# One core, 64k tokens through a graph layer and a mixture of experts: merged logits and ranks, new orders of loop, head and drain, 71 blocks a pass, and W_o in fp16 parts

## The chip, the core and the metric

One NeuronCore of a Trainium2 chip runs the whole kernel in one launch. The engines are TensorE (matmuls), VectorE, ScalarE, GpSimd (POOL in the profile) and SyncE (SP, which issues DMAs here). The metric is the device time in microseconds of one execution.

## The reference

`x` holds 128 graphs of 128 nodes with 256 features (16,384 tokens). `LN` is a layer norm over the features.

```
x0 = LN(x)
h  = relu(LN((2L/lam_max - I) @ x0 @ Wc + bc)*g1 + be1)      # lam_max: largest eigenvalue of L
x1 = h + x0
o  = masked 4-head attention(x1; Wq, Wk, Wv) @ Wo + bo       # softmax in f32, mask from adj
x2 = LN(x1 + o)*g2 + be2
xg = x + LN(x2 + gelu(x2@W1 + b1)@W2 + b2)*g3 + be3
t  = LN(xg)
out = xg + t + sum over the top 2 of 8 experts e of w_e * (gelu(t@w1[e]+b1[e])@w2[e]+b2[e])
```

w_1 and w_2 are the softmax over the two largest router logits `t @ router_w.T`. Results are f32.

## The kernel before

**Head.** 25 squarings of a 128x128 matrix give lam_max. Between them the weights are loaded and split: ScalarE writes an fp16 high part of 64 x W (`split_hi`), VectorE the fp16 low part (`split_lo`). A product with such weights is three fp16 products (`PARTS`: high x high, low x high, high x low). `w_o` and `w_f2` stay f32, and an f32 matmul runs as two passes of a slower kind.

**Group pipeline.** 32 groups of 512 tokens (4 graphs) go through eight stages. Each engine runs an order of its own, written out by hand in its `tick`; `m0` is the group that enters at this tick, `m7` the one that entered seven ticks ago. `pipeline` unrolls the first 10 ticks (fill), loops over 22 and unrolls 7 more (drain). VectorE has orders of its own for fill and drain, ScalarE and POOL for the drain, the others have one `tick`. Engines meet by counting semaphores. All TensorE results go through four PSUM tensors D0 to D3 of 1024 f32 a partition, so who may write which of them, and when, is part of the order. TensorE's tick: second half of `mix_values` (m3), scores (m2), W2 (`project`, m6), W_o (m3), first half of W1 (m5), logits (m7), second half of W1, `mix_graph` (m0), V (m2), turning of the probabilities, W_c (m0), first half of `mix_values`, second turning (m2), `ranks` (m7), q and k (m1). `project` and `split_rows` differ in kind: the first is f32, the second fp16 in three parts. `transposed` copies for the fp16 operands are made by transposing DMAs on SP (x1s, x2s, tT).

POOL multiplies the exponentials by the inverse row sums (`normalise`), adds a row to the residual (`x_res`) and scatters the tokens' rows to their experts' slots in DRAM by indirect DMA. While the pipeline runs, each tick also loads and splits a 128-column piece of the experts' weights (`expert_piece`) and writes zeros over the slots' tails.

Router logits are 6 matmuls of 8 columns for each graph. A token's slot is its rank among the tokens of its expert so far, from 14 matmuls with a triangle of ones or a full matrix of ones:

```python
for j in range(T):
    for i in range(j + 1):
        pe.matmul(bank[:, j * 2 * E:(j + 1) * 2 * E],
                  ones_h[:, :] if i < j else before_h[:, :], picked[:, i],
                  start=(i == 0), stop=(i == j))
```

**Expert passes.** The slots hold the tokens by first choice, then by second choice. Two passes of NBLK = 72 blocks of 256 slots each (`moe_tick`): load, turn on TensorE, first product, gelu, second product, scaling, indirect DMA out. `two_passes` unrolls 8 blocks of each pass and loops over the rest in steps of 8 (NROW row buffers).

Of the kernel before, what the change touches and what calls it, by code (L numbers as in the profile page):

```python
# [13 lines left out]
ds = bass.ds  # L14
# [77 lines left out]
def two_passes(eng, count, depth, tick, step):  # L92

    assert count % step == 0 and depth <= step
    for k in range(2):
        for u in range(k * count, k * count + step):
            tick(Group(eng, u), None)
        with eng.Fori(k * count + step, (k + 1) * count - 1, step) as i:
            cache = {}
            for u in range(step):  # L100
                tick(Group(eng, u, i, cache), k)
    for u in range(2 * count, 2 * count + depth - 1):
        tick(Group(eng, u), None)


def build_program(nc, x, adj, Wc, bc, g1, be1, Wq, Wk, Wv, Wo, bo, g2, be2, W1, b1, W2, b2, g3, be3,
# [20 lines left out]
    NBLK = TOK // BLK + E  # L127
# [9 lines left out]
    with ctx:  # L137
# [19 lines left out]
        w_o = sb("w_o", [P, KC, D])  # L157
# [3 lines left out]
        w_rs = sb("w_rs", [P, 2, KC, E], F16)  # L161
# [29 lines left out]
        oT = sb("oT", [P, KC, GT])  # L191
# [33 lines left out]
        picked = sb("picked", [P, T, 2, E], F16)  # L225
# [33 lines left out]
        assert NBLK == (E + 1) * NROW  # L259
# [14 lines left out]
        def tiles(t):  # L274
# [6 lines left out]
              .rearrange("p (s c n) -> p s c n", s=2, c=KC) for t in (x1s, x2s)]  # L281
        xp_v = xps[:, :, :, :].rearrange("p s c (j n) -> p s c j n", j=T)
# [12 lines left out]
        eig_act = sem("eig_act")  # L295
# [4 lines left out]
        trace_done = sem("trace_done")  # L300
# [3 lines left out]
        stats_step = [sem(f"stats_step{i}") for i in range(5)]  # L304
        whitened = {i: sem(f"whitened{i}") for i in (1, 2, 3,)}
        scaled = {i: sem(f"scaled{i}") for i in (3,)}
# [21 lines left out]
        q_ready = sem("q_ready")  # L328
        k_done = sem("k_done")
        k_ready = sem("k_ready")  # L330
        v_done = sem("v_done")
        sc_done = [sem(f"sc_done{i}") for i in range(2)]
# [5 lines left out]
        pv_done = {i: sem(f"pv_done{i}") for i in (1,)}  # L338
        oT_ready = {i: sem(f"oT_ready{i}") for i in (1,)}
# [29 lines left out]
        weight_step = sem("weight_step")  # L369
        mt_loaded = [sem(f"mt_loaded{i}") for i in range(NROW)]  # L370
# [19 lines left out]
        def split_jobs():  # L390
            jobs = [(Wc.rearrange("(c p) n -> p c n", p=P), [P, KC, D], w_c[:, 0], w_c[:, 1])]
            for i, w in enumerate((Wq, Wk, Wv)):
                jobs.append((w.rearrange("(c p) n -> p c n", p=P), [P, KC, D],
                             w_qkv[:, i, 0], w_qkv[:, i, 1]))
            jobs.append((W1.rearrange("(c p) n -> p c n", p=P), [P, KC, HID], w_f1[:, 0], w_f1[:, 1]))
            jobs.append((None, [P, KC, E], w_rs[:, 0], w_rs[:, 1]))
            return jobs
# [3 lines left out]
        def staged(n):  # L401
            if n < 4:
                return stage[:, n * KC * D:(n + 1) * KC * D].rearrange("p (a b) -> p a b", a=KC)
            if n == 5:
                return w_r[:, :, :]
            return zb[:, :, :].rearrange("p j f -> p (j f)").rearrange("p (a b) -> p a b", a=KC)
# [5 lines left out]
        def _(sp):  # L412
# [14 lines left out]
            sp.dma_start(w_o[:, :, :], Wo.rearrange("(c p) n -> p c n", p=P)).then_inc(w_loaded[2], 16)  # L427
# [21 lines left out]

            def tick(u):  # L450
                m0, m1, m2, m3, m5, m6, m7 = (u.back(k) for k in (0, 1, 2, 3, 5, 6, 7))
# [3 lines left out]
                if m2.active(NG):  # L455
                    own_wait(sp, const_ready, (x1lo_ready, m2.n(1)))
                    if m3.active(NG):
                        own_wait(sp, const_ready, (v_done, m3.n(1)))
                    sp.dma_start_transpose(turned(x1s), in_line(x1r)).then_inc(x1_turned, 16)
                if m5.active(NG):  # L460
# [5 lines left out]
                if m0.active(NG):  # L466
                    at = piece_rows(m0)
                    if m1.active(NG):
                        sp.wait_ge(piece_lo, m1.n(1))
                    expert_piece(m0, at)  # L470
                if m6.active(NG):
                    row = m6.n(0, T)
                    sp.dma_start(x_res[:, :, :], x_v[:, ds(row, T), :]).then_inc(xres_loaded, 16)
# [5 lines left out]
            pipeline(sp, NG, 8, tick, 10)  # L479
# [13 lines left out]
            def moe_tick(u, k):  # L493
                b = u
                if b.active(2 * NBLK):
# [3 lines left out]
                    if b.has(NROW):  # L499
                        sp.wait_ge(y_ready, b.n(1 - NROW))  # L500
# [7 lines left out]
                if b.active(2 * NBLK) and (k == 1 or b.off >= NBLK):  # L508
                    if b.reg is None and b.off == NBLK:

                        for i in range(NY):
                            sp.wait_ge(y_scattered[i], 16 * TB * NBLK // NY)
# [15 lines left out]
        def _(pool):  # L528
# [5 lines left out]
            pool.memset(before_h[:, :], 1.0)  # L534
            pool.memset(ident[:, :], 0.0)
# [38 lines left out]
            def tick(u):  # L574
                m0, m1, m5, m6, m7 = (u.back(k) for k in (0, 1, 5, 6, 7))
                if m1.active(NG):
                    pool.wait_ge(rinv_ready[1], m1.n(1))
                    normalise(1).then_inc(prob_ready[1], 1)
                if m5.active(NG):
                    pool.wait_ge(xres_loaded, m5.n(1, 16))  # L580
                    pool.tensor_tensor(x_res[:, :, :], x_res[:, :, :], rows[:, BE3].unsqueeze(1).to_broadcast([P, T, D]), ALU.add).then_inc(xres_ready, 1)
                if m7.active(NG):
                    scatter(m7, 3)
                if m6.active(NG):
                    own_wait(pool, const_ready, (slot_ready, m6.n(1)))
                    scatter(m6, 0)
                    scatter(m6, 1)
# [3 lines left out]
                if m6.active(NG):  # L591
                    scatter(m6, 2)

            def drain_tick(u):
                m1, m5, m6, m7 = (u.back(k) for k in (1, 5, 6, 7))
                if m1.active(NG):
                    pool.wait_ge(rinv_ready[1], m1.n(1))
                    normalise(1).then_inc(prob_ready[1], 1)
                if m5.active(NG):
                    pool.wait_ge(xres_loaded, m5.n(1, 16))  # L600
                    pool.tensor_tensor(x_res[:, :, :], x_res[:, :, :], rows[:, BE3].unsqueeze(1).to_broadcast([P, T, D]), ALU.add).then_inc(xres_ready, 1)
                if m7.active(NG):
                    scatter(m7, 3)
                if m6.active(NG):
                    own_wait(pool, const_ready, (slot_ready, m6.n(1)))
                    scatter(m6, 0)
                    scatter(m6, 1)
                    scatter(m6, 2)

            pool.wait_ge(w_loaded[1], 16 * 11)  # L610
            pipeline(pool, NG, 8, tick, 10, drain=drain_tick)
# [16 lines left out]
            for i in range(NY):  # L628
                pool.wait_ge(y_scattered[i], 16 * TB * 2 * NBLK // NY)
# [3 lines left out]
        def _(act):  # L633
            act.wait_ge(eig_dve, 1)
            act.activation(sabs[:, :], S2[:, :], ACT.Abs, accum_out=tiny[:, 0:1]).then_inc(eig_act, 1)
# [30 lines left out]
            def tick(u):  # L666
                m0, m1, m2, m3, m4, m5, m6, m7, m9 = (u.back(k) for k in (0, 1, 2, 3, 4, 5, 6, 7, 9))
                if m4.active(NG):
                    act.activation(root0[:, 2], lnv[:, 2], ACT.Exp, scale=-0.5).then_inc(root_step[2], 1)
                if m5.active(NG):  # L670
                    act.activation(x2r[:, 0], x2[:, m5.par()], ACT.Copy).then_inc(x2hi_ready, 1)
                if m7.active(NG):
                    act.wait_ge(stats_step[4], m7.n(0, 3, 3))
                    act.activation(lnv[:, 4], mv[:, 4, :, 1], ACT.Ln, bias=eps[:, 0:1]).then_inc(root_step[4], 1)
                if m3.active(NG):
                    act.activation(oT[:, :, 0:256], D1[:, 0:512].rearrange("p (c n) -> p c n", c=KC), ACT.Copy)
                if m7.active(NG):
                    act.wait_ge(root_step[4], m7.n(0, 2, 1))
                    act.activation(root0[:, 4], lnv[:, 4], ACT.Exp, scale=-0.5).then_inc(root_step[4], 1)
                if m2.active(NG):  # L680
                    act.wait_ge(q_done, m2.n(1))
                    act.activation(flat(qT[:, :, :]), D2[:, :], ACT.Copy, scale=1 / WS).then_inc(q_ready, 1)
                    act.wait_ge(k_done, m2.n(1))
                    act.activation(flat(kT[:, :, :]), D3[:, :], ACT.Copy, scale=1 / WS).then_inc(k_ready, 1)
                if m3.active(NG):
                    act.wait_ge(pv_done[1], m3.n(1))
                    act.activation(oT[:, :, 256:512], D2[:, 0:512].rearrange("p (c n) -> p c n", c=KC), ACT.Copy).then_inc(oT_ready[1], 1)
# [5 lines left out]
                if m1.active(NG):  # L693
                    act.wait_ge(refine_step[1], m1.n(0, 4, 4))
                    whiten(hb, tiles(D0[:, :]), shifts[:, 1], rstd[:, 1]).then_inc(whitened[1], 1)
                if m0.active(NG, 1):
                    act.wait_ge(stats_step[0], m0.n(0, 2, 2))
                    act.activation(lnv[:, 0], mv[:, 0, :, 1], ACT.Ln, bias=eps[:, 0:1]).then_inc(root_step[0], 1)
                if m7.active(NG):
                    act.wait_ge(t_ready, m7.n(1))  # L700
                    act.activation(tr[:, 0], row_out[:, m7.par(), :, TC:ID], ACT.Copy).then_inc(trhi_ready, 1)
                if m0.active(NG, 1):
                    act.wait_ge(root_step[0], m0.n(0, 2, 1))
                    act.activation(root0[:, 0], lnv[:, 0], ACT.Exp, scale=-0.5).then_inc(root_step[0], 1)
# [1415 lines left out]
```

## Time and profile before

| | |
|---|---|
| median of 3 runs | 1876.81 us (1874.99 to 1877.84) |
| profiled execution | 1880.25 us, span 1878.5 us |
| TensorE busy | 1713.2 us (91%) |
| VectorE busy | 1613.5 us (86%) |
| ScalarE busy | 1452.0 us (77%) |
| GpSimd busy | 824.7 us (44%) |
| chain that ended last | TensorE 57%, VectorE 27%, issue 8%, ScalarE 5%, DMA 2% |

Busy shares are means over the whole span; the stages differ, and each is read by itself. A matmul's shown duration contains a tail that lies under the next one, so the time of a group of matmuls is best taken from its start to the start of the next.

### The profile page before, as it was taken

The page shows a single profiled execution, that of the slowest core. Times are in us where ns is not written, and L with a number is a line of the kernel's source. Part 1 is how long each engine was busy: PE and PEld are TensorE (multiplying, and loading weights), DVE is VectorE, ACT ScalarE, POOL GpSimd, SP SyncE. Part 2 cuts the span into 40 slices and gives each one's busy share as a digit, 9 for nine tenths or more (in the row PEclk, how much of TensorE's full clock was granted, in tenths as well). Part 3 has the DMA queues.
Part 4 walks back from the last instruction along what each step waited for, and adds up shares of the span by engine and source line. Part 5 has one row for each costly group of instructions (what it writes and reads, how often), then busy time and mean ns, then how long its engine had stood idle before and what let it go on. Part 6 is the DMA issues. An engine that isn't in the chain of part 4 may idle for free.

```text
span 1878.5 us, 45740 instructions
## 1 busy us (share of the span) xinstructions
PE 1713.2 (91%) x13222; PEld 1316.6 (70%) x13223; DVE 1613.5 (86%) x4932; ACT 1452.0 (77%) x3544; POOL 824.7 (44%) x665
## 2 busy tenths in 40 slices
PE   6498999999999999999999999987089999899996
PEld 4366777777777777777777777664067787778775
DVE  5557799999999999999999999876668888788886
ACT  2468888888988888889888888865178998666664
POOL 0011123444344434443444353445436766566675
PEclk9899999999999999999999999998589999999998
DMA  5122244444444444445434543334545555477774
GB/s 131 48 48 52 65 85 112 109 102 109 111 105 102 107 119 103 97 109 122 100 97 107 126 102 81 94 87 119 141 144 178 175 168 164 150 228 234 229 233 124
DMA packets 349755, 231.01 MB, mean 123 GB/s; under 512 B 221291, under 2 KB 332909, under 8 KB 349552
## 3 DMA queue, kind: packets, MB, share of 16 engines
q1 hardware_dynamic: 323568, 162.54, 36.2%
q0 software_dynamic: 26112, 67.55, 10.3%
q8 instruction: 37, 0.61, 0.1%
q14 instruction: 38, 0.31, 0.1%
HBM read 99.49 MB, written 84.38 MB: 98 GB/s over the span
## 4 chain that ended last, share of the span: by engine, by line
PE 57%; DVE 27%; issue 8%; ACT 5%; DMA 2%; POOL 1%; SPq 1%; DVEq 0%; ACTq 0%; POOLq 0%
PE D L1893 11%; PE D L2087 11%; PE D L2069 10%; PE D L1903 10%; DVE st L923 6%; DVE oneh L1062 3%; PE D L2055 3%; PE D L1931 3%; PE D L1946 3%; DVE shifts L1413 2%; PE D L1918 2%; DVE xps L1047 2%; DMA tT<-tr 1%; DVE hb L1392 1%; DVE mv L929 1%
## 5 line engine op out<-in xcount | busy, mean ns | idle before, releaser
L563 POOL TENSOR_TENSOR prob<-prob,rinv 128x1024 f32<-128x1024 f32 x64 | 131.4, 2054 | 603.8 <-DVE rinv L1407 295.9
L569 POOL DMA_INDIRECT choice_rows<-row_out,slot_now x256 | 284.0, 1109 | 245.2 <-DVE row_out L1535 127.1
L2087 PE MATMUL D<-m_w,prob 128*128 x1728 | 222.1, 276 | 16.7 <-issue 13.3
L1893 PE MATMUL D<-w_f,hid 128*128 128x256 f32 x1024 | 229.6, 383 | 0.0
L1893 PEld LDWEIGHTS D<-w_f,hid 128*128 128x128 f32 x1024 | 196.9, 192 | 30.4
L2087 PEld LDWEIGHTS D<-m_w,prob 128*128 128x128 f16 x1728 | 157.2, 97 | 75.7 <-issue 48.7
L620 POOL DMA_INDIRECT partial_sums<-x,idx x144 | 163.5, 1136 | 99.6 <-DVE x L1813 60.1
L620 POOL DMA_INDIRECT out_dram<-x,idx x144 | 166.7, 1157 | 81.4 <-DVE x L1813 41.2
L643 ACT ACTIVATE prob<-prob,nmx 128x128 f32<-128x128 f32 x512 | 197.6, 393 | 4.8 <-DVE nmx L1097 4.7
L880 ACT ACTIVATE prob<-D,m_b 128x256 f16<-128x256 f32 x288 | 120.8, 470 | 90.4 <-PE D L2069 90.4
L1903 PE MATMUL D<-x2s,w_f 128*128 128x512 f16 x768 | 179.0, 384 | 4.5 <-DMA x2s<-x2r 3.0
L1903 PE MATMUL D<-x1s,w_qkv 128*128 128x512 f16 x768 | 172.6, 381 | 0.0
L1802 DVE SCALAR_TENSOR_TENSOR x<-D,m_b 128x512 f32<-128x512 f32 x144 | 99.5, 691 | 42.5 <-issue 40.6
L1903 PEld LDWEIGHTS D<-x2s,w_f 128*128 128x128 f16 x768 | 73.2, 98 | 87.8 <-DVE zb L1574 5.2
L1903 PEld LDWEIGHTS D<-x1s,w_qkv 128*128 128x128 f16 x768 | 73.5, 98 | 84.5 <-issue 2.4
L880 ACT ACTIVATE hid<-D,m_b 128x256 f32<-128x256 f32 x288 | 120.9, 479 | 0.0
L1792 DVE TENSOR_TENSOR prob<-hid,prob 128x512 f16<-128x512 f32 x144 | 99.5, 691 | 22.8 <-ACT hid L880 18.7
L1893 PE MATMUL D<-w_o,oT 128*128 128x256 f32 x512 | 115.7, 379 | 0.0
L2069 PE MATMUL D<-x2s,m_w 128*128 128x256 f16 x864 | 107.4, 274 | 5.3 <-DVE x2s L1786 5.3
L2069 PE MATMUL D<-x1s,m_w 128*128 128x256 f16 x864 | 108.9, 276 | 0.1
L1893 PEld LDWEIGHTS D<-w_o,oT 128*128 128x128 f32 x512 | 97.3, 190 | 16.2
L1946 PE MATMUL D<-pT,v 128*64 128x128 f32 x1024 | 101.2, 279 | 3.3 <-ACT pT L821 2.4
(423 smaller groups left out, 4286.3 us busy)
## 6 DMA issues: line engine op xcount, KB each, us to landing
x_in<-in_x_dram SPq DMA_DIRECT2D x32, 512.0 KB, 5.3
x_res<-in_x_dram SPq DMA_DIRECT2D x32, 512.0 KB, 4.8
row_out<-choice_rows SPq DMA_DIRECT2D x36, 260.0 KB, 2.8
row_out<-choice_rows SPq DMA_DIRECT2D x36, 258.0 KB, 2.8
x<-choice_rows SPq DMA_DIRECT2D x18, 260.0 KB
x<-choice_rows SPq DMA_DIRECT2D x18, 258.0 KB
hb<-partial_sums SPq DMA_DIRECT2D x18, 256.0 KB
yb<-partial_sums SPq DMA_DIRECT2D x18, 256.0 KB, 3.7
```

The costliest lines, as they stand in the source:

```text
L563: return pool.tensor_tensor(prob[:, jj], prob[:, jj], rinv[:, jj].unsqueeze(2).to_broadcast([P, 8, P]), ALU.mult)
L569: pool.indirect_dma_start(out=slots[k], in_=row_out[:, g.par(), j, FROM[k]:FROM[k] + WIDTH[k]], in_offset=None, out_offset=bass.IndirectOf ...
L620: pool.indirect_dma_start(out=(partial, out_rows)[part], in_=y_out[b.off % NY][:, j, :], in_offset=None, out_offset=bass.IndirectOffsetOnA ...
L643: last = act.activation(prob[:, jj, i], prob[:, jj, i], ACT.Exp, bias=nmx[:, jj, i:i + 1], scale=float(1 / np.sqrt(HD)), accum_out=rsum[:, ...
L880: last = act.activation(dst[:, m, 0:BLK], D1[:, b.par() * 512 + m * BLK:b.par() * 512 + (m + 1) * BLK], ACT.Gelu, bias=m_b1[:, ds(e * KC + ...
L923: last = dve.bn_stats(st[:, k, j], src[:, j])
L1792: dve.tensor_tensor(hS[:, b.par(), 1], hid[:, 2 * b.par():2 * b.par() + 2, 0:BLK], hS[:, b.par(), 0], ALU.subtract).then_inc(mh_lo, 1)
L1893: last = pe.matmul(bank[:, j * D:(j + 1) * D], lhs[:, c, j * P:(j + 1) * P], w[:, c], start=False, stop=(j % 2 == 1 and c == chunks - 1))
L1903: last = pe.matmul(bank[:, m * GT:(m + 1) * GT], w[:, a, c, col + m * P:col + (m + 1) * P], parts[:, b, c], start=(n == 0), stop=(n == len ...
L1946: last = pe.matmul(bank[r * HD:(r + 1) * HD, col:col + P], v[:, g.par(), 2 * jj + j, h * HD:(h + 1) * HD], pT[:, r * 4 + j * 2 + m], start ...
L2069: last = pe.matmul(D1[:, b.par() * 512 + m * BLK:b.par() * 512 + (m + 1) * BLK], m_w[:, 0, a, ds(e * ES + c * D + m * P, P)], tS[b.par()][ ...
L2087: last = pe.matmul(D2[:, b.par() * 512 + j * D:b.par() * 512 + (j + 1) * D], hS[:, b.par(), p, c, j * P:(j + 1) * P], m_w[:, 1, a, ds(e * ...
```

## The change

1. W_o is staged like the other split weights (`JOBS` 6, into `yb`; high part on ScalarE after squaring 15, low part on VectorE after squaring 24). The heads' outputs `oT` are kept as an fp16 high part (ScalarE, where an f32 copy was) and a low part (VectorE, new, two operations of 512 elements a tick). W_o's product is `split_rows` with 24 fp16 matmuls; `yb` takes the factor 1/64 into the instruction that adds x1.
2. `logits` multiplies the high part of t by both parts of the router's weights in one matmul of 16 columns and the low part by the high one: 16 matmuls for a group, not 24. VectorE adds the two columns of a pair (`tensor_reduce`) where it scaled before; the factor 1/64 goes into the exponential.
3. `ranks` uses a fifth, zero column group in `picked` and wide matmuls: 5, not 14.
4. TensorE, VectorE, ScalarE, POOL and SP each get an order for fill, loop and drain. `expert_piece` belongs to m2, no longer m0. x_res' load waits for `xn_ready` of the group ahead. PSUM tensors are assigned anew.
5. NBLK becomes 71. `two_passes` unrolls 7 blocks and loops over 64.
6. Semaphores are renamed to make room (`eig_act`, `trace_done`, `q_ready` go).

```diff
-    NBLK = TOK // BLK + E
+    NBLK = (TOK + E * (BLK - 1)) // BLK
...
-        w_o = sb("w_o", [P, KC, D])
+        w_o = sb("w_o", [P, 2, KC, D], F16)
...
-        oT = sb("oT", [P, KC, GT])
+        oT = sb("oT", [P, 2, KC, GT], F16)
...
             def logits(bank):
                 for j in range(T):
-                    n = 0
-                    for a, b in PARTS:
+                    for b in range(2):
                         for c in range(KC):
-                            last = pe.matmul(bank[:, j * E:(j + 1) * E], t_v[:, b, c, j], w_rs[:, a, c],
-                                             start=(n == 0), stop=(n == len(PARTS) * KC - 1))
-                            n += 1
+                            last = pe.matmul(bank[:, j * 2 * E:(j * 2 + 2 - b) * E], t_v[:, b, c, j],
+                                             w_rs[:, c, 0:2 - b].rearrange("p a e -> p (a e)"),
+                                             start=(b == 0 and c == 0), stop=(b == 1 and c == KC - 1))
...
             def ranks(bank):
...
+                F, flags = 2 * E, picked[:, :, :, :].rearrange("p j k e -> p (j k e)")
+                pe.matmul(bank[:, 0:(T + 1) * F], before_h[:, :], flags, start=True, stop=False)
+                for i in range(1, T + 1):
+                    last = pe.matmul(bank[:, i * F:(T + 1) * F], ones_h[:, :], flags[:, 0:(T + 1 - i) * F],
+                                     start=False, stop=(i == T))
```

The new loop order of TensorE, with its waits:

```diff
+            def tick(u):
...
+                    pe.wait_ge(t_turned, m7.n(1, 16))
+                    logits(D2[:, 512:1024]).then_inc(lg_done, 1)
...
+                        pe.wait_ge(zb_ready, m6.n(0, 2, 2))
+                    split_rows(D3, w_qkv[:, 2], x1_v).then_inc(v_done, 1)
...
+                    mix_graph(D0, x0[:, m0.par()]).then_inc(xp_done, 1)
...
+                    pe.wait_ge(prob_ready[0], m2.n(1))
+                    turn_probs(D2, 0).then_inc(pT_done[0], 1)
...
+                    split_cols(D1, w_f1, 0, x2_v).then_inc(f1_done[0], 1)
...
+                    split_cols(D3, w_f1, 2 * P, x2_v).then_inc(f1_done[1], 1)
...
+                    mix_values(m2, D2[:, 512:1024], 0).then_inc(pv_done[0], 1)
...
+                    ranks(D2[:, 0:512]).then_inc(rank_done, 1)
...
+                    pe.wait_ge(xplo_ready, m0.n(1))
+                    split_rows(D0, w_c, xp_v, BIAS_C).then_inc(h_done, 1)
...
+                    turn_probs(D1, 1).then_inc(pT_done[1], 1)
...
+                    split_cols(D3, w_qkv[:, 0], 0, x1_v).then_inc(q_done, 1)
...
+                    pe.wait_ge(pT_ready[1], m2.n(0, 2, 2))
+                    mix_values(m2, D2[:, 0:512], 1).then_inc(pv_done[1], 1)
...
+                    split_cols(D1, w_qkv[:, 1], 0, x1_v).then_inc(k_done, 1)
+                    pe.wait_ge(k_ready, m1.n(1))
+                    scores(D1, 0).then_inc(sc_done[0], 1)
...
+                        pe.wait_ge(oTlo_ready[1], m2.n(1))
+                    scores(D2, 1).then_inc(sc_done[1], 1)
...
+                    project(D3, hid, w_f2, HC, BIAS_2).then_inc(f2_done, 1)
...
+                        pe.wait_ge(score_step[0], m1.n(0, 3, 1))
+                    split_rows(D1, w_o, oT_v, BIAS_O).then_inc(wo_done, 1)
```

POOL's and part of SP's:

```diff
+                if m4.active(NG):
+                    pool.wait_ge(xres_loaded, m4.n(1, 16))
+                    pool.tensor_tensor(x_res[:, :, :], x_res[:, :, :], rows[:, BE3].unsqueeze(1).to_broadcast([P, T, D]), ALU.add).then_inc(xres_ready, 1)
...
+                if m0.active(NG):
+                    pool.wait_ge(rinv_ready[0], m0.n(1))
+                    normalise(0).then_inc(prob_ready[0], 1)
+                    pool.wait_ge(rinv_ready[1], m0.n(1))
+                    normalise(1).then_inc(prob_ready[1], 1)
...
+                if m6.active(NG):
+                    row = m6.n(0, T)
+                    if m7.active(NG):
+                        sp.wait_ge(xn_ready, m7.n(0, 2, 2))
+                    sp.dma_start(x_res[:, :, :], x_v[:, ds(row, T), :]).then_inc(xres_loaded, 16)
+                if m0.active(NG, 1):
+                    row = m0.n(0, T)
+                    sp.dma_start(x_in[:, m0.par()], x_v[:, ds(row, T), :]).then_inc(x_loaded[m0.par()], 16)
+                if m2.active(NG):
+                    at = piece_rows(m2)
+                    expert_piece(m2, at)
```

VectorE's loop order, in words: aggregates of h, x_in's statistics, the roots' refinements, `oT`'s low parts, first scores' minimum and maximum, `tr`'s low part, second scores, h x g1, `zb` from `f2_done` with its statistics, `rinv` 0, x2's two multiplications, yb, `lg`, x1, top and indices, flags, x1's low part, `rinv` 1, yb's statistics, xps' low part, `m_w`'s low part, `zb` x g3, `zb` + x_res (`xn_ready`), slots, statistics of `zb`, x2's low part, h's statistics.

## Rows read from the trace of the kernel before

**Rows 1.** TensorE in order of time, fill: start, us, operation, [idle before, releaser].
```profile
92.39 3.68 PE L1884 MATMUL D<-LT,x 128*128 128x128 f32 x16 [8.09 <-ACT x L662]
...
121.90 2.68 PE L1884 MATMUL D<-LT,x 128*128 128x128 f32 x16 [2.46 <-ACT x L662]
...
144.93 0.60 PE L1878 MATMUL D<-bias_h,spread_h 128*128 128x512 f16 x2 [1.56 <-DVE prob L1088]
...
151.45 2.05 PE L1884 MATMUL D<-LT,x 128*128 128x128 f32 x16 [2.46 <-ACT x L662]
...
183.15 1.95 PE L1884 MATMUL D<-LT,x 128*128 128x128 f32 x16
```

**Rows 2.** Busy time by stretch: length, then each engine, clock, DMA share, GB/s.
```profile
121.90:151.45 29.55, 25.52 (x189) 19.53 (x189) 19.31 (x59) 21.45 (x63) 4.13 (x2) 0.94 0.21 50
183.15:220.47 37.32, 36.22 (x248) 27.09 (x246) 25.21 (x74) 29.97 (x76) 4.57 (x3) 1.00 0.29 68
637.00:674.45 37.45, 37.17 (x286) 28.03 (x285) 36.29 (x124) 33.33 (x84) 15.41 (x12) 1.00 0.44 109
```

**Rows 3.** Chain that ended last: drain's DMA, then five expert blocks.
```profile
1271.47 7.78 DMA tT<-tr
...
1337.06 6.65 DMA tT<-tr
...
1422.09 0.44 PE D L2055 x4
...
1438.39 0.44 PE D L2055 x4
```

**Rows 4.** TensorE in order of time, one tick of the loop.
```profile
643.61 0.18 PE L1964 MATMUL D<-picked,before_h 128*128 128x16 f16 x1 [0.28 <-DVE picked L1068]
...
643.98 5.34 PE L1903 MATMUL D<-x1s,w_qkv 128*128 128x512 f16 x24
...
660.53 3.62 PE L1893 MATMUL D<-w_o,oT 128*128 128x256 f32 x16
...
666.57 0.75 PE L1956 MATMUL D<-w_rs,tT 128*128 128x8 f16 x24
667.18 2.75 PE L1903 MATMUL D<-x2s,w_f 128*128 128x512 f16 x12
...
671.55 2.78 PE L1918 MATMUL D<-w_qkv,x1s 128*128 128x256 f16 x24
```

**Rows 5.** ScalarE in the same tick: the copy of k.
```profile
649.35 1.02 ACT L684 ACTIVATE kT<-D 128x1024 f32<-128x1024 f32 x1 [0.57 <-PE D L1903]
```

**Rows 6.** VectorE in the same tick.
```profile
668.65 1.86 DVE L1413 SCALAR_TENSOR_TENSOR shifts<-mv,rstd 128x4 f32<-128x4 f32 x1
...
673.66 1.22 DVE L1047 TENSOR_TENSOR xps<-D,xps 128x1024 f16<-128x1024 f32 x1
...
675.64 2.44 DVE L1062 TENSOR_TENSOR oneh<-eighth,topf 128x32 f32<-128x32 f32 x2
```

**Rows 7.** POOL in the same tick.
```profile
668.26 2.23 POOL L563 TENSOR_TENSOR prob<-prob,rinv 128x1024 f32<-128x1024 f32 x1 [13.52 <-DVE rinv L1407]
...
673.80 1.89 POOL L563 TENSOR_TENSOR prob<-prob,rinv 128x1024 f32<-128x1024 f32 x1 [0.89 <-DVE rinv L1428]
675.66 2.37 POOL L581 TENSOR_TENSOR x_res<-x_res,rows 128x1024 f32<-128x1024 f32 x1
```

**Rows 8.** Chain that ended last, fill: one pass of exponentials.
```profile
146.24 3.19 ACT prob L643 x16
```

**Rows 9.** VectorE's low parts of staged weights in the head.
```profile
L916 DVE SCALAR_TENSOR_TENSOR w_qkv<-hid,w_qkv x3: 687/687/687, 17.5 to 22.5; 128x512 f16<-128x512 f32 x3
```

**Rows 10.** DMA issues of the page: KB each, median us to landing.
```profile
x_in<-in_x_dram SPq DMA_DIRECT2D x32, 512.0 KB, 5.3
x_res<-in_x_dram SPq DMA_DIRECT2D x32, 512.0 KB, 4.8
```

More of the change, by code:

```diff
@@ L92, in two_passes @@
 def two_passes(eng, count, depth, tick, step):
-    assert count % step == 0 and depth <= step
+    peel = (count - 1) % step + 1
+    assert depth <= peel
     for k in range(2):
-        for u in range(k * count, k * count + step):
+        first = k * count + peel
+        for u in range(k * count, first):
             tick(Group(eng, u), None)
-        with eng.Fori(k * count + step, (k + 1) * count - 1, step) as i:
+        at = first % step
+        with eng.Fori(first - at, (k + 1) * count - at - 1, step) as i:
             cache = {}
-            for u in range(step):
+            for u in range(at, at + step):
                 tick(Group(eng, u, i, cache), k)
@@ L478, in _ @@
             sp.wait_ge(const_ready, 1)
-            pipeline(sp, NG, 8, tick, 10)
+            pipeline(sp, NG, 8, tick, 10, fill=fill_tick, drain=drain_tick)
             zeroed = NG + NG // 2
@@ L499, in moe_tick @@
                     if b.has(NROW):
-                        sp.wait_ge(y_ready, b.n(1 - NROW))
+                        early = b.reg is not None and k == 0 and b.off < NROW
+                        sp.wait_ge(y_ready, b.n((2 if early else 1) - NROW))
                     row = sp.value_load(blk_row[0:1, ds(b.n(), 1)], min_val=0, max_val=ROWS - BLK)
@@ L860, in _ @@
             act.wait_ge(lt_ready, 1)
-            pipeline(act, NG, 8, tick, 10, drain=drain_tick)
+            pipeline(act, NG, 8, tick, 10, fill=fill_tick, drain=drain_tick)
             act.wait_ge(table_ready, 1)
@@ L1067, in pick @@
                 for k in range(2):
-                    last = dve.tensor_tensor(picked[:, :, k], oneh[:, :, k],
+                    last = dve.tensor_tensor(picked[:, 0:T, k], oneh[:, :, k],
                                              sign[:, :].unsqueeze(1).to_broadcast([P, T, E]), ALU.mult)
@@ new lines, in tick @@
+                if m2.active(NG):
+                    dve.reciprocal(rinv[:, 1], rsum[:, 1]).then_inc(rinv_ready[1], 1)
+                if m3.active(NG):
+                    stats(m3, 2, yb, HALVES[1]).then_inc(stats_step[2], 1)
+                if m0.active(NG):
+                    dve.wait_ge(xphi_ready, m0.n(1))
+                    low(D0, xps).then_inc(xplo_ready, 1)
+                if m2.active(NG):
+                    col = m2.n(0, P)
+                    dve.scalar_tensor_tensor(out=m_w[:, :, 1, ds(col, P)], in0=piece[:, :, :], scalar=WS,
+                                                 in1=m_w[:, :, 0, ds(col, P)], op0=ALU.mult, op1=ALU.subtract).then_inc(piece_lo, 1)
@@ L1475, in tick @@
+                if m2.active(NG):
+                    col = m2.n(0, P)
+                    dve.wait_ge(piece_hi, m2.n(1))
+                    dve.scalar_tensor_tensor(out=m_w[:, :, 1, ds(col, P)], in0=piece[:, :, :], scalar=WS,
+                                                 in1=m_w[:, :, 0, ds(col, P)], op0=ALU.mult, op1=ALU.subtract).then_inc(piece_lo, 1)
                 if m6.active(NG):
@@ L1959, in logits @@
                 return last
             def ranks(bank):
-                for j in range(T):
-                    for i in range(j + 1):
-                        pe.matmul(bank[:, j * 2 * E:(j + 1) * 2 * E],
-                                  ones_h[:, :] if i < j else before_h[:, :], picked[:, i],
-                                  start=(i == 0), stop=(i == j))
-                for i in range(T):
-                    last = pe.matmul(bank[:, T * 2 * E:(T + 1) * 2 * E], ones_h[:, :], picked[:, i],
-                                     start=(i == 0), stop=(i == T - 1))
@@ new lines, in drain_tick @@
+                if m1.active(NG):
+                    pe.wait_ge(k_ready, m1.n(1))
+                    scores(D1, 0).then_inc(sc_done[0], 1)
+                    if m2.active(NG):
+                        pe.wait_ge(oTlo_ready[1], m2.n(1))
+                    scores(D2, 1).then_inc(sc_done[1], 1)
+                if m5.active(NG):
+                    pe.wait_ge(hid_ready[1], m5.n(1))
+                    project(D3, hid, w_f2, HC, BIAS_2).then_inc(f2_done, 1)
+                if m2.active(NG):
+                    if m1.active(NG):
+                        pe.wait_ge(score_step[0], m1.n(0, 3, 1))
+                    pe.wait_ge(oTlo_ready[1], m2.n(1))
+                    split_rows(D1, w_o, oT_v, BIAS_O).then_inc(wo_done, 1)
@@ L2038, in _ @@
             pe.wait_ge(lt_ready, 1)
             pe.wait_ge(w_loaded[1], 16 * 11)
-            pe.wait_ge(w_loaded[2], 16 * 2)
+            pe.wait_ge(w_loaded[2], 16)
             pe.wait_ge(stage_lo, len(JOBS))
             pe.wait_ge(bias_ready, 6)
-            pipeline(pe, NG, 8, tick, 10)
+            pipeline(pe, NG, 8, tick, 10, fill=fill_tick, drain=drain_tick)
             pe.wait_ge(table_ready, 1)
```

1645 lines of the change are left out of this document (949 added, 696 removed).

## The prediction

> **What bounds the kernel now.** I read the page's slices first, then each engine's busy time by stretch, then one tick of the loop engine by engine in order of time, then the chain of waits for head, drain and expert passes. The reader is to see four stages. Ticks of the group pipeline begin where TensorE starts `mix_graph`: at 92.4, 121.9, 151.5 and 183.2 us [rows 1], and in the loop every 37.45 us, 22 times. In the loop [rows 2] TensorE is busy 37.17 us of 37.45, VectorE 36.29, ScalarE 33.33: TensorE and VectorE are both full, and each waits for the other once a tick. The 29.5 us ticks at 122 to 151 us are another matter: there TensorE is busy 25.5 us, and the rest is two waits. The drain is one chain through VectorE, ScalarE, a transposing DMA and TensorE, and the two expert passes are TensorE alone, some 3.26 us a block [rows 3].
>
> The profiled execution took 1880.25 us for a span of 1878.5, 3.4 above the median of 1876.81. The sum below is a difference to that execution; I put it on the median.
>
> **TensorE's share of a tick.** W_o costs 16 f32 pieces in 3.62 us and becomes 24 fp16 matmuls of 256 columns, which take 2.78 us where V does the same: -0.84. (Each has about 0.17 us of tail under the next operation; the sums take it off.) Logits are 24 matmuls in 0.61 us (666.57 to 667.18), 25 ns each, and become 16: -0.20. Ranks are 14 in 0.37 us (643.61 to 643.98) and become 5, of 16 to 80 columns; at 25 to 40 ns each -0.2. In all -1.25 of 36.93, so 35.7 us of work [rows 4].
>
> **What the new loop order adds to it.** Before, `mix_values` stood between k and the scores, and hid ScalarE's copy of k. Now `k_ready` is waited for straight behind k, and the scores, W2's and W_o's matmuls queue behind it. The copy took 1.02 us, with a hand-over at each end [rows 5]: +1.25. TensorE's own tick is 35.7 + 1.25 = 36.95 us. The fill's and the drain's orders keep `mix_values` between the two, so there the 1.25 is gained whole.
>
> **VectorE's share.** Start to start, a 1024-element operation costs 1.13 us, a 512-element one 0.60, one row of statistics 0.33. The tick has 11, 10 and 20 of them, 1.6 us of aggregates, 1.3 of maxima, indices and `m_w`, and some 49 small ones at 0.085: 32.1 us. The rest of 37.45 is 3.8 us in which it is held and 1.5 of short waits. The change adds two 512-element subtractions for the low part of `oT`: +1.2; the scaling moved into yb's instruction and the pair-sum that makes `lg` cost what they replace (0.60 and 0.1).
>
> The 3.8 us is the row to learn from. An operation on 4 elements, `shifts`, took 1.86 us, and two on 32 elements, `oneh`, 2.44 us; POOL's `prob` multiplication ran from 668.26 to 670.49 and its `x_res` addition from 675.66 to 678.03, and both stalls end with them. But xps' subtraction and yb's statistics ran through POOL's other multiplication without delay [rows 6, 7]. So operations with two inputs in SBUF are held, and those with one input, or one from PSUM, are not. The Trainium skill, SBUF — State Buffer, section "SBUF: two separate sides", calls the port pair an exclusive lock that the first taker keeps for its whole instruction, and counts two SBUF inputs among what needs it: by that rule the trace agrees, and the new `oT` subtractions, which read PSUM, stay free; were every VectorE operation held for POOL's 6.2 us, the tick would be 40.7 us instead of the 36.8 below.
>
> I laid the new order out in time from these durations. The `x_res` addition moves: its load now waits for `xn_ready`, about 31 us into VectorE's tick, and lands about 4.8 us later [rows 10], so POOL adds from about 36.2 to 38.6. That falls on h's statistics (1.3), aggregates and x_in's statistics (1.3), none of which is held: 2.1 saved. The multiplication of head pair 0 is released just ahead of x2's two multiplications and holds the second: 1.9. That of pair 1 runs beside statistics and xps' subtraction: 0.35. Held 2.25 instead of 3.8, waits 1.2: 33.3 + 2.25 + 1.2 = 36.8 us.
>
> **The cycle through both.** From `f2_done` VectorE needs 16.2 us in the new order to xps' low part (TensorE waits for it before W_c), and TensorE from there to the next `f2_done` 3.06 + 0.87 + 2.6 + 1.5 + 2.6 + 1.25 + 2.0 + 7.46 = 21.3; with hand-overs 37.7 us. The same way of adding gives 20.9 + 16.5 = 37.4 for the old cycle through `picked`, against 37.45 measured. So the loop lies between 36.95 (TensorE alone) and 37.7; nearest to it is the cycle, whose terms are coarser. I take 37.4: 22 ticks at -0.05, -1 us. TensorE's gain of 1.25 is eaten by k's copy and VectorE's extra 1.2.
>
> **Fill.** Ticks at 92, 122 and 151 us last 29.5 to 31.7 us. In the middle one TensorE stood 1.56 us for the second scores and 2.46 for ScalarE's x0, which stands behind eight exponentials of 3.19 us [rows 1, 8]. The new fill whitens x0 ahead of the exponentials, runs `mix_graph` early, lets W_o write D1, free after the first scores, and has 1.25 us less work. Against that, V and `mix_graph` alone must cover the path scores, maximum, exponentials (3.2), POOL (2.2) to the turning of the probabilities. I take -3.5 a tick, between 0 (a new wait there) and -5.3 (waits and work): 3 x 3.5 = -10.5. The four ticks from 183 us on are full of matmuls (36.2 of 37.3 us busy [rows 2]); they lose 0.9 of the 1.25 each, the rest going to VectorE's tick: -3.6.
>
> **Head.** W_o's staging adds one subtraction of 512 elements behind the last squaring, on the path; Q's took 0.687 us [rows 9]: +0.6. The DMA is the same, and the high part runs under a squaring.
>
> **Drain.** The last ticks, 21.9 us each (three from 1271.47 to 1337.06), follow one chain: statistics, roots, whitening, fp16 copy, subtraction, a transposing DMA of 6.7 to 7.8 us, logits, top, flags, `zb` [rows 3]. The new drain keeps all of it and adds `zb` x G3 (1.13) behind the top; the two full ticks ahead lose some work. 0, between -8 and +6.
>
> **Expert passes.** 72 blocks a pass become 71. Five blocks took 16.3 us, 3.26 each [rows 3]. Two blocks: -6.5. One load in eight of the first pass waits for one more block, seven blocks (23 us) ahead instead of eight: 0. With a peel of 7 the 64 looped blocks stay.
>
> **Moved DMAs.** Each expert piece and its blanks (four DMAs, 2.5 us of SP) go two ticks later. In the loop SP queues x_in's load behind `x_res`' and its new wait; x_in is issued at 31.8 us and lands 5.3 us later [rows 10], at 37.1, where VectorE wants it at 37.8. 0, with 0.7 us to spare.
>
> Sum: -1 - 10.5 - 3.6 + 0.6 + 0 - 6.5 = -21.0 us, so 1880.25 becomes 1859.2 and the median 1876.8 becomes 1856.
>
> **Rivals.**
> A, the loop is faster: the cycle's terms are too coarse and TensorE's 36.95 rules. For it: VectorE alone needs 36.8. Against: the old cycle was met within 0.1. 22 x 0.4 = 9 more, and some of the drain: 1844. Chance 0.17.
> B, slower: the `x_res` addition comes late. It has 3.1 us of unheld VectorE work to fall on, needs 2.37 and has some 0 to 0.5 us of slack; each microsecond later is one more held, to 2.1. Then VectorE's tick is 36.8 + 2.1 = 38.9 and, with x_in late too, waits with it; at 38.5 the 26 full ticks cost +27 to the old ones, less 10.5 and 6.5, plus 0.6: 1888. It decides from a tick of 38.1 on. For it: the load is now tied to `xn_ready` and shares the queues with x_in. Chance 0.22.
> C, the fill gains nothing: the path through exponentials and POOL replaces the two waits removed. 1856 + 14 = 1870. Chance 0.19.
> The forecast, 1847 to 1866 by itself, has 0.42.
>
> **Chances and range.** Less than 0.2% (3.75 us) is about what a measurement of this kernel cannot tell from no change. The forecast and A are faster; C is, but for a third of it; B is slower, but for a sixth: faster 0.70, same 0.10, slower 0.20. Leaving out the far ends of A and B gives 1835 to 1887.
>
> **What would show it.** Ticks of 37.4 us in the loop, with TensorE idle about 1.2 us ahead of the scores; `x_res` beside statistics with none of VectorE's small operations near 2 us there, and one x2 multiplication near 2.5 us; fill ticks near 26 us; drain ticks near 21.9; 142 blocks at 3.26. It is wrong if the loop is off by more than 0.5 us a tick, 11 us in all, or if the fill's ticks stay at 29.5.

## The result, and the profile after

The changed kernel takes 1873.63 us (median of 20 runs, 1869.69 to 1876.57) against 1877.46 of the kernel before (20 runs): ratio 0.9976, 95% interval 0.9969 to 0.9983. It is 3.8 us faster; forecast were 20.8. The time lies inside the range of 1835 to 1887 and on the side that was forecast, but the size is a fifth of it. The profiled execution has a span of 1872.5 us, 6.0 less than the one before, and the two can be set side by side at events that both have:

| stretch | forecast | measured |
|---|---|---|
| start to the scores of the eighth group (head and fill) | -13.5 | -7.8 (313.41 to 305.58) |
| first tick of the loop's orders | 0 | +1.9 (37.73 to 39.59) |
| 22 ticks | -1 | +7.5 (37.453 to 37.795 each) |
| last scores to the experts' first matmul (with the tick before, drain) | 0 | -4.1 |
| expert passes | -6.5 | -3.5 |
| sum | -21.0 | -6.0 |

So the loop went the wrong way and the fill brought half. Stretches of the new kernel first, as [rows 2] of before: an early tick of the fill, a full one, one of the loop (length, then PE, PEld, DVE, ACT and POOL busy, clock, DMA share, GB/s).

```profile
114.59:142.52 27.93, 24.83 (x198) 18.33 (x197) 21.74 (x59) 19.44 (x58) 4.25 (x2) 0.94 0.20 48
171.13:208.22 37.09, 35.91 (x256) 26.27 (x255) 29.71 (x71) 31.92 (x89) 6.61 (x3) 1.00 0.28 65
663.02:700.81 37.79, 36.15 (x278) 26.82 (x277) 35.67 (x126) 32.77 (x86) 15.28 (x11) 1.00 0.41 104
```

In the loop no engine is fuller than before: TensorE fell from 37.17 to 36.15 us, VectorE from 36.29 to 35.67, at a granted clock of 1.00, and yet the tick is longer. That points to a cycle through two engines, in which each waits for the other in turn; the experiments test it. TensorE in order of time, that tick of the loop, as [rows 4]:

```profile
663.02 1.95 PE L2095 MATMUL D<-LT,x 128*128 128x128 f32 x16
665.39 1.09 PE L2148 MATMUL D<-ident,prob 128*128 128x128 f32 x8 [0.42 <-DVE lg L1629]
666.31 5.34 PE L2114 MATMUL D<-x2s,w_f 128*128 128x512 f16 x24
...
673.25 0.59 PE L2089 MATMUL D<-bias_h,spread_h 128*128 128x512 f16 x2
...
681.52 2.76 PE L2114 MATMUL D<-x1s,w_qkv 128*128 128x512 f16 x12
685.40 2.06 PE L2142 MATMUL D<-kT,qT 64*128 64x128 f32 x32 [1.11 <-ACT kT L847]
...
695.17 2.78 PE L2129 MATMUL D<-w_o,oT 128*128 128x256 f16 x24
697.79 0.55 PE L2166 MATMUL D<-w_rs,tT 128*128 128x16 f16 x16
698.19 2.78 PE L2129 MATMUL D<-w_qkv,x1s 128*128 128x256 f16 x24
```

W_o is 2.62 from start to start, logits 0.40, ranks 0.15 (673.10 to 673.25), and k's copy is exposed, as the prediction had it. New is a wait of 0.42 for `lg`. VectorE in the same stretch, and then POOL, as [rows 6] and [rows 7]:

```profile
671.81 1.21 DVE L1227 TENSOR_TENSOR xps<-D,xps 128x1024 f16<-128x1024 f32 x1
...
680.01 1.42 DVE L1101 BATCH_NORM_STATS2 st<-D 128x6 f32<-128x256 f32 x4
...
681.83 1.41 DVE L1101 BATCH_NORM_STATS2 st<-x_in 128x6 f32<-128x256 f32 x4
...
694.94 0.69 DVE L1589 TENSOR_TENSOR zb<-D,x 128x512 f32<-128x512 f32 x1 [0.65 <-PE D L2104]
...
698.26 0.64 DVE L1615 TENSOR_TENSOR x<-yb,rows 128x512 f32<-128x512 f32 x1
698.81 2.39 DVE L1616 TENSOR_TENSOR x<-yb,rows 128x512 f32<-128x512 f32 x1
701.12 0.68 DVE L1621 SCALAR_TENSOR_TENSOR yb<-D,x 128x512 f32<-128x512 f32 x1
...
702.86 0.19 DVE L1629 TENSOR_REDUCE lg<-D 128x32 f32<-128x64 f32 x1
```

```profile
671.35 1.90 POOL L616 TENSOR_TENSOR prob<-prob,rinv 128x1024 f32<-128x1024 f32 x1 [8.49 <-DVE rinv L1676]
...
680.34 2.35 POOL L651 TENSOR_TENSOR x_res<-x_res,rows 128x1024 f32<-128x1024 f32 x1 [4.67 <-DMA x_res<-in_x_dram]
...
698.43 2.22 POOL L616 TENSOR_TENSOR prob<-prob,rinv 128x1024 f32<-128x1024 f32 x1 [7.21 <-DVE rinv L1610]
```

The x_res addition now runs beside two groups of statistics, neither of them longer than elsewhere; only x2's second multiplication is held, 2.39 us instead of 0.68. It stands on the way from `f2_done` (694.94) to everything that TensorE wants next: `lg`, `yb`, `x1`, and xps' low part. From zb's first half to the end of xps' low part VectorE takes 15.87 us in every tick, and from there to the next zb it is 21.92, 37.79 together. The kernel before has 14.59 and 22.87 (37.46).

The fill, TensorE in order of time, as [rows 1], from W_o of one tick to W_c of the next:

```profile
139.90 2.78 PE L2129 MATMUL D<-w_o,oT 128*128 128x256 f16 x24
142.52 1.95 PE L2095 MATMUL D<-LT,x 128*128 128x128 f32 x16
144.31 2.78 PE L2129 MATMUL D<-w_qkv,x1s 128*128 128x256 f16 x24
150.04 1.94 PE L2148 MATMUL D<-ident,prob 128*128 128x128 f32 x8 [2.96 <-POOL prob L616]
152.24 1.03 PE L2089 MATMUL D<-bias_h,spread_h 128*128 128x512 f16 x2 [0.25 <-DVE xps L1227]
```

The two waits of [rows 1], 1.56 and 2.46, are gone, and one of 2.96 (2.25 a tick earlier) for POOL's multiplied probabilities stands in their place. The second wait costs more than its length. Right behind it, from 150.04 to 152.2 us, the granted clock was 0.50, the level of 1.2 GHz, and the same turning of probabilities took 1.94 us there and 1.04 to 1.09 elsewhere. Between the scores of these two groups (136.84 to 165.45 us) the mean clock was 0.94; in the same interval of the kernel before (141.31 to 170.40) it was 1.00. That interval shrank by 0.5 us only, where the two ahead of it shrank by 2.8 and 1.6.

### The profile page after: what moved, and what is told of

Its sections match the earlier page's. It is cut to its first block and busy times, and to the rows that moved or that the text cites. A ratio compares the mean times of both kernels' runs of the same rounds, so it can differ in the third digit from the quotient of the medians.

```text
span 1872.5 us, 44800 instructions
## 1 busy us (share of the span) xinstructions
PE 1677.9 (90%) x12878; PEld 1274.4 (68%) x12879; DVE 1606.6 (86%) x4985; ACT 1436.3 (77%) x3533; POOL 803.4 (43%) x662
## 5 line engine op out<-in xcount | busy, mean ns | idle before, releaser
L622 POOL DMA_INDIRECT choice_rows<-row_out,slot_now x256 | 266.8, 1042 | 115.5 <-issue 68.2
L688 POOL DMA_INDIRECT out_dram<-x,idx x142 | 161.8, 1139 | 83.9 <-DVE x L2024 46.3
L2157 PEld LDWEIGHTS D<-pT,v 128*64 128x64 f32 x1024 | 86.9, 138 | 30.1 <-issue 27.0
L711 ACT ACTIVATION_READ_ACCUMULATOR prob<-prob,nmx 128x1 f32 x512 | 95.6, 187 | 0.0
```

Of the source, the lines that this page charges most:

```text
L622: pool.indirect_dma_start(out=slots[k], in_=row_out[:, g.par(), j, FROM[k]:FROM[k] + WIDTH[k]], in_offset=None, out_offset=bass.IndirectOf ...
L688: pool.indirect_dma_start(out=(partial, out_rows)[part], in_=y_out[b.off % NY][:, j, :], in_offset=None, out_offset=bass.IndirectOffsetOnA ...
L711: last = act.activation(prob[:, jj, i], prob[:, jj, i], ACT.Exp, bias=nmx[:, jj, i:i + 1], scale=float(1 / np.sqrt(HD)), accum_out=rsum[:, ...
L2157: last = pe.matmul(bank[r * HD:(r + 1) * HD, col:col + P], v[:, g.par(), 2 * jj + j, h * HD:(h + 1) * HD], pT[:, r * 4 + j * 2 + m], start ...
```

## The experiments

Each is timed against the kernel before, whose medians were 1877.7 to 1878.9 us; "the new kernel" is the changed one, 1873.6.

**1. The reciprocal behind x2's multiplications.**

```diff
-                if m2.active(NG):
-                    dve.wait_ge(exp_done[0], m2.n(1))
-                    dve.reciprocal(rinv[:, 0], rsum[:, 0]).then_inc(rinv_ready[0], 1)
                 if m4.active(NG):
...
                     dve.tensor_tensor(x2[:, m4.par(), HALVES[1]], yb[:, HALVES[1]], row(G2), ALU.mult).then_inc(x2_ready, 1)
+                if m2.active(NG):
+                    dve.wait_ge(exp_done[0], m2.n(1))
+                    dve.reciprocal(rinv[:, 0], rsum[:, 0]).then_inc(rinv_ready[0], 1)
```

> The new kernel with one line moved in VectorE's loop order: the reciprocal of head pair 0 stands behind the two multiplications of x2, no longer ahead of them. Theory: a loop tick of 37.79 us is TensorE's own 35.9, 1.2 of waiting for k's copy, 0.2 for pT and 0.42 for lg, and the last comes from the multiplication of x2 that is held (2.39 us in place of 0.68) by POOL's multiplication. Then both multiplications take 0.68, the wait for lg goes, and the tick is 37.37: 22 ticks at -0.42, about -9 us to the new kernel, 1864. Rival, VectorE itself is full and sets the tick: it loses the whole 1.7 us, tick 36.1, -37 us. Rival, POOL only moves the hold to another operation: tick 37.8, 0.

1856.03 us, ratio 0.9892 (0.9873 to 0.9911): 17.6 less than the new kernel, from one moved instruction. The tick is 37.01 us, -0.79 and not -0.42; the rivals' 36.1 and 37.8 did not come. VectorE, then POOL:

```profile
690.50 0.68 DVE L1612 TENSOR_TENSOR x<-yb,rows 128x512 f32<-128x512 f32 x1
691.11 0.68 DVE L1613 TENSOR_TENSOR x<-yb,rows 128x512 f32<-128x512 f32 x1
691.71 0.19 DVE L1616 RECIPROCAL rinv<-rsum 128x8 f32<-128x8 f32 x1
691.82 0.64 DVE L1621 SCALAR_TENSOR_TENSOR yb<-D,x 128x512 f32<-128x512 f32 x1
692.38 0.74 DVE L1101 BATCH_NORM_STATS2 st<-zb 128x6 f32<-128x256 f32 x2
```

```profile
691.99 1.89 POOL L616 TENSOR_TENSOR prob<-prob,rinv 128x1024 f32<-128x1024 f32 x1 [9.90 <-DVE rinv L1616]
```

POOL's multiplication now lies on yb, which reads PSUM, and on statistics, and holds neither. VectorE's part of the cycle falls from 15.87 to 14.18, by the whole hold; the other part becomes 22.82, since TensorE's own work with its wait for k's copy now decides: 37.0, the prediction's 36.95 for TensorE alone. The expectation was too small because the wait for `lg` is shown with 0.42 but was 0.58 (start to start, mix_graph takes 1.79 here and 2.37 there), and a wait of 0.17 for pT ahead of the second mix_values went with it.

**2. k ahead of mix_values.** ScalarE's copies of k and of oT's second half are exchanged as well.

```diff
+                if m2.active(NG):
+                    pe.wait_ge(pT_ready[1], m2.n(0, 2, 2))
+                if m1.active(NG):
+                    split_cols(D1, w_qkv[:, 1], 0, x1_v).then_inc(k_done, 1)
                 if m2.active(NG):
...
-                    pe.wait_ge(pT_ready[1], m2.n(0, 2, 2))
                     mix_values(m2, D2[:, 0:512], 1).then_inc(pv_done[1], 1)
                 if m1.active(NG):
-                    split_cols(D1, w_qkv[:, 1], 0, x1_v).then_inc(k_done, 1)
                     pe.wait_ge(k_ready, m1.n(1))
```

> The new kernel with TensorE's loop order changed at one place: k stands ahead of the second half of mix_values, which then covers ScalarE's copy of k, and ScalarE copies k ahead of the second half of oT. Theory: the wait of 1.2 us in front of the scores goes, but oT's copy and low part now come 1.2 later and hold the second scores about 0.5: tick 37.1, 22 x -0.7 = -15 us to the new kernel, 1858. Rival, VectorE sets the tick: nothing changes, 37.8, since it only waits longer at other places.

1861.91 us, ratio 0.9908 (0.9886 to 0.9929), tick 37.17. The theory's 37.1 held and VectorE's rival of 37.8 fell: VectorE's part stays 15.87, the other falls from 21.92 to 21.3. TensorE's waits for `lg` stay (the first line), those for k's copy are gone. Waits of TensorE from 420 to 1000 us (total, times, longest):

```profile
PE D L2148 <- DVE lg L1629: 6.2, 16, 0.4
PE D L2142 <- DVE oT L1533: 4.8, 14, 0.6
```

**3. Both moves.**

> The new kernel with both moves, the reciprocal of pair 0 behind x2's multiplications and k ahead of the second half of mix_values. Theory: the two add up, tick 37.79 - 0.42 - 0.7 = 36.7, -24 us to the new kernel, 1850, and TensorE waits under 1 us a tick. Rival, with TensorE free of both, VectorE's own 36.1 us with its short waits of 1.2 is the bound: 37.3, -11 us.

1841.52 us, ratio 0.9805 (0.9787 to 0.9823). The tick is 36.305, below the theory's 36.7, and the two gains (0.79 and 0.62) add up to 1.41 of the 1.49. TensorE waits only for oT's low part:

```profile
PE D L2142 <- DVE oT L1533: 5.1, 16, 0.3
```

It is busy 35.98 us of 36.30: here TensorE does bound the loop, and the rival's 37.3 for VectorE fell. The four kernels agree with the longer of two numbers. The cycle is 15.87 + 21.92 = 37.8 in the new kernel, 14.2 + 21.9 = 36.1 without the hold, 37.1 with k moved and 14.2 + 21.3 = 35.5 with both moves; TensorE's own time is 37.0 with k's copy exposed and 36.0 to 36.3 without. The ticks are 37.8, 37.0, 37.1 and 36.3.

**4. The fill's exponentials ahead of yb's whitening.**

```diff
-                if m4.active(NG):
-                    act.wait_ge(refine_step[2], m4.n(0, 4, 4))
-                    whiten(yb, yb, shifts[:, 2], rstd[:, 2]).then_inc(whitened[2], 1)
                 if m2.active(NG):
                     act.wait_ge(score_step[0], m2.n(0, 3, 3))
                     exps(0).then_inc(exp_done[0], 1)
+                if m4.active(NG):
+                    act.wait_ge(refine_step[2], m4.n(0, 4, 4))
+                    whiten(yb, yb, shifts[:, 2], rstd[:, 2]).then_inc(whitened[2], 1)
```

> The new kernel with the fill's order changed alone: ScalarE does the exponentials of pair 0 ahead of yb's whitening, VectorE scales the maxima ahead of h x g1 and inverts the sums of pair 0 ahead of x2. Theory: in the early ticks TensorE stands 2.3 to 3.0 us for the multiplied probabilities (scores, maximum, exponentials, POOL), the path that my third rival named; two thirds of that wait go in each of three ticks, but W_c and x1 stand behind it on VectorE and take part back: -1 us a tick, -3 us to the new kernel. Rival, the fill is bound by the chain yb, x2, x1, x1s: the exponentials now delay it by 3.1 us a tick, +5 or more.

1877.05 us, ratio 0.9998 (0.9987 to 1.0008), 3.4 more than the new kernel. TensorE in the same stretch of the fill, and in the tick behind it:

```profile
146.12 1.07 PE L2148 MATMUL D<-ident,prob 128*128 128x128 f32 x8 [0.61 <-POOL prob L616]
151.34 1.03 PE L2089 MATMUL D<-bias_h,spread_h 128*128 128x512 f16 x2 [4.15 <-DVE xps L1227]
...
178.47 1.89 PE L2114 MATMUL D<-x2s,w_f 128*128 128x512 f16 x4 [2.94 <-DVE yb L1409]
```

The wait for POOL shrinks from 2.96 to 0.61, and 4.15 for xps and 2.94 for yb come up. The rival had the sign, with +5 or more against +3.4: two chains share ScalarE and VectorE, and here the one that went second was late. The last two early ticks together are as long as in the new kernel (26.2 + 30.0 against 27.9 + 28.6 us); the loss is in the tick from 171 us, 40.6 for 37.1, where the granted clock was 0.96 in place of 1.00.

**5. 71 blocks alone**, in the kernel before.

```diff
-    NBLK = TOK // BLK + E
+    NBLK = (TOK + E * (BLK - 1)) // BLK
```

> The kernel before with 71 blocks a pass and a peel of 7, nothing else. My prediction: two blocks at 3.26 us, -6.5 us to the kernel before, 1871. Rival, read from the trace after: of the two passes only 3.5 us went, since a block in the loop with a load that waits for one block more is paced by other things than TensorE: -3.5, 1874.

1873.09 us, ratio 0.9974 (0.9964 to 0.9983): -4.9 +- 1.8. The step is real; the interval holds both expectations and doesn't tell them apart.

**6. The merged logits and ranks alone**, in the kernel before.

> The kernel before, old orders everywhere, with the merged logits and ranks alone (38 small matmuls of a tick become 21, 0.4 us of TensorE less). Theory: logits and ranks lie on the old cycle through picked, so the tick falls by 0.2 to 0.4: -5 to -10 us with fill and drain. Rival, VectorE paces the old loop and the small matmuls were in TensorE's slack: 0, within 1 us a run.

1870.46 us, ratio 0.9956 (0.9943 to 0.9969), -8.3. The theory's -5 to -10 held, though the tick is 37.28, -0.17, a little less than its 0.2 to 0.4: 22 ticks give -3.8 and the last tick and the drain -4.2. Seventeen small matmuls a tick saved in the old order gave about twice the gain of the whole change.

**7. The arithmetic in the old order**: experiment 6 and W_o in fp16 parts, with `oT`'s low parts ahead of the scores' minimum.

```diff
+                if m3.active(NG):
+                    dve.wait_ge(oThi0, m3.n(1))
+                    dve.tensor_tensor(oT[:, 1, :, 0:256], D1[:, 0:512].rearrange("p (c n) -> p c n", c=KC), oT[:, 0, :, 0:256], ALU.subtract).then_inc(oTlo[0], 1)
+                    dve.wait_ge(oT_ready[1], m3.n(1))
+                    dve.tensor_tensor(oT[:, 1, :, 256:512], D2[:, 0:512].rearrange("p (c n) -> p c n", c=KC), oT[:, 0, :, 256:512], ALU.subtract).then_inc(oTlo[1], 1)
```

> The kernel before, old orders everywhere, with the merged logits and ranks and W_o in fp16 parts (the two low parts of oT stand on VectorE ahead of the scores' minimum), 72 blocks. Theory: TensorE loses 1.25 us a tick, but VectorE gets 1.2 more and was busy 36.3 of 37.45, so its cycle closes later: tick 37.9 to 38.5, +10 to +20 us to the kernel before. It would say that the new order is what lets the new arithmetic cost nothing in the loop. Rival, the low parts fill VectorE's wait for the scores and TensorE's 36.2 decides: tick 36.5, -20 us.

1967.07 us, ratio 1.0472 (1.0458 to 1.0485), tick 40.87. The theory had the sign and not the size: +3.4 a tick, not 0.5 to 1. TensorE stands for the low part ahead of the scores, then for xps. The scores of two ticks, then the bias of W_c:

```profile
610.18 2.06 PE L1954 MATMUL D<-kT,qT 64*128 64x128 f32 x32 [2.33 <-DVE oT L1339]
...
649.94 3.10 PE L1954 MATMUL D<-kT,qT 64*128 64x128 f32 x32 [2.42 <-DVE oT L1339]
...
675.76 0.61 PE L1901 MATMUL D<-bias_h,spread_h 128*128 128x512 f16 x2 [0.81 <-DVE xps L1055]
```

Not all of it is waiting. Ticks come in two lengths, 39.7 and 41.3 us, with a mean granted clock of 1.00 in the short ones and 0.96 in the long ones, three of four. In the long ones the clock falls to 0.50, the level of 1.2 GHz, in the middle of the scores behind the wait of 2.3 to 2.4 us (0.50 from 651.0 to 653.8 us), and the scores take 3.10 to 3.68 us in place of 2.06. So the waits cost 2.4 of the 3.6 a tick against experiment 6, and the clock 1.2 on average. The new order is worth more than 80 us against the fp16 parts at this place of the old one; another place for the low parts wasn't tried.

**8. Both moves, and the fill's reciprocal between yb's halves.**

> The third experiment's kernel (both moves in the loop) with two more in VectorE's fill order: the scaled maxima and yb's shifts ahead of h x g1, and the inverse sums of pair 0 between the halves of yb, so that POOL starts 0.7 to 1.2 us earlier. Theory, TensorE's waits of 2.3 to 3.0 us in the early ticks end with POOL's multiplication: each of three ticks is 0.7 to 1.2 shorter, -3 us to that kernel, 1838.5. Rival, the chain through x1 decides: 0, 1841.5.

1838.57 us, ratio 0.9779 (0.9763 to 0.9796), the fastest of all; against experiment 3 the intervals overlap. The waits for POOL fell from 2.26 and 2.96 in experiment 3 to 1.32 and 2.49, those for xps went from 0.53 and 1.13 to 1.13 and 0.70. The gain over experiment 3 isn't shown.

**9. lg ahead of the hold.**

```diff
+                if m7.active(NG):
+                    dve.wait_ge(lg_done, m7.n(1))
+                    dve.tensor_reduce(lg[:, :, :], D2[:, 512:1024][:, 0:T * 2 * E].rearrange("p (j a e) -> p j e a", j=T, a=2), AX_X, ALU.add).then_inc(top_step, 1)
                 if m4.active(NG):
                     dve.wait_ge(whitened[2], m4.n(1))
```

> The new kernel with one instruction moved in VectorE's loop order: the pair-sum that makes lg stands ahead of x2's two multiplications, while the reciprocal of pair 0 stays where it is, so that POOL still holds one multiplication of x2 for 1.7 us. It tells apart what the hold costs by itself and what it costs through lg, for which TensorE waits before it turns the probabilities. Theory: only the way through lg counts; its wait of 0.6 us goes, and up to 0.2 comes back at W1, which needs yb's second half behind the hold: tick 37.2 to 37.4, -9 to -13 us to the new kernel, 1862. Rival, the held 1.7 us are VectorE's time and VectorE sets the tick: it stays at 37.8, 1873.

1876.28 us, ratio 0.998 (0.9971 to 0.999), tick 37.93. The theory fell, and the rival's 37.8 was met within 0.13. TensorE no longer waits for `lg`, but one step on for yb:

```profile
667.98 1.04 PE L2148 MATMUL D<-ident,prob 128*128 128x128 f32 x8
669.30 5.35 PE L2114 MATMUL D<-x2s,w_f 128*128 128x512 f16 x24 [0.29 <-DVE yb L1631]
```

VectorE, with the hold still in it:

```profile
663.75 0.23 DVE L1613 TENSOR_REDUCE lg<-D 128x32 f32<-128x64 f32 x1
663.94 2.31 DVE L1618 TENSOR_TENSOR x<-yb,rows 128x512 f32<-128x512 f32 x1
```

The two parts are 16.0 and 21.9 us. What costs is the length of VectorE's part as a whole: take one wait away, and the same cycle shows at another.

## Why the prediction was right or wrong

**TensorE's share** was right: W_o, logits and ranks have the expected durations, and 36.95 us for TensorE alone is the 37.0 that experiment 1 shows. **k's copy** was right: 1.11 of idle time shown, and covering it gave 0.62 a tick, the rest going to oT's low part. **VectorE's holds** were right in kind and size: one x2 multiplication held 1.71 for 1.9, the x_res addition on statistics, xps free. By the Trainium skill's SBUF — State Buffer, section "SBUF: two separate sides", a VectorE operation with two SBUF inputs is blocked while a POOL operation that reads SBUF holds the shared pair of ports. The traces agree: the same multiplication took 2.39 us beside POOL's in the new kernel, and 0.68 ahead of it in experiment 1.

**The loop's tick** was the step that failed. The working had two ends, TensorE's 36.95 and the cycle's 37.7, and took 37.4 between them. The cycle's terms were good (16.2 and 21.3 us with hand-overs; measured 15.87 and 21.92), and it is the longer of two conditions that both have to hold, so the tick is their maximum, not a value between; experiments 1 to 3 bear this out. With 37.7 the loop would have been +5.5 us instead of -1; measured is +7.5, and 1.9 for the change of order at its first tick, which the sum left out (TensorE waits 1.31 us for x1s and 1.60 for k there). The prediction priced the hold of 1.9 in VectorE's tick, and its 16.2 for the cycle is near the measured 15.87 only with the hold in it, but it did not ask what the cycle would be without. It would be 36.1, and experiment 1 shows that the hold is all of the excess over TensorE's own time.

**The fill** failed in size. From scores to scores, three early intervals gave 4.9 (82 to 170 us before) and four gave 6.8 (to 202 us), where 10.5 were forecast for three; the three full ticks behind them gave only 1.0, against 3.6 forecast for four. The mechanism is rival C's: the path through exponentials and POOL took the place of both waits, as the rows after show, and its longer wait was followed by a lower granted clock, which neither the sum nor the rival had. The one other order of ScalarE that was tried, in experiment 4, did not free it. Rival C's own time of 1870 is nearer than the forecast's, but by luck: it kept the loop at -1.

**The head** was right: mix_graph begins at 43.85 for 43.30, +0.55 for +0.6. **The drain**, put at 0 between -8 and +6, was -4.1 with its last full tick; experiment 6 finds 4.2 us in the same stretch from the small matmuls alone, so no gain of the new drain order is shown. **Expert passes**: -3.5 in the trace, -4.9 in experiment 5, for -6.5. Blocks are not 3.26 us apart throughout: over most of the first pass they are 3.38 before and 3.42 after, and the one block fewer took 1.0 us off that pass and 2.5 off the second. What paces the blocks was not tried. **The moved DMAs** were right: x_in's wait is at most 0.6 us, in 7 ticks of 16. **Rival B** did not come: x_res fell where it should.

Of the 15 us between the forecast -21.0 and the measured -6.0 in the profiled executions, the loop has 8.5 and its first tick 1.9, head and fill have 5.7 and the expert passes 3.0; the drain gave 4.1 back.

One thing in the fill stays open. In the execution shown TensorE waits 0.8 us for k at 268 us; in six other kernels with this or nearly this fill it waits 2.1 to 3.0 at the same matmuls, behind a pause of some 2 us in VectorE for which no release is recorded. Differences of that size between single executions are not read as effects here.

## What to carry to other kernels

When two engines hand work to each other once a tick, write down each engine's own time and the length of every cycle through both, and take the largest, not a value between them. Look up which operations a stall holds and whether they lie in that cycle: 1.7 us there cost 0.79 a tick until TensorE's own time took over, and moving the releasing instruction past two others removed it. If only the shown wait is taken away, the next one on the same chain appears.

## What the runs showed of the hardware

The same POOL multiplication beside VectorE costs 1.7 us or nothing, by the operands of VectorE's operation (two in SBUF, or one in PSUM, or statistics). A wait shown behind a group of matmuls is short by the tail of the last of them: 0.42 was shown where 0.58 was lost. After waits of TensorE of 2.3 to 3.0 us the granted clock was in places 0.50 for 2 to 3 us: in the fill of the new kernel, and in three of four loop ticks of experiment 7, where such a tick is 1.6 us longer than one at 1.00 with the same wait.
